# Cross-attention and experts: relayout issued per part, a new order of work on every engine, and the first layernorm's normalisation on ScalarE

**Profiler page.** The page is one execution under the profiler, slowest core; times in us unless marked ns, Lnnn a source line. Parts: engine busy times, 40 slices in busy tenths (PEclk is TensorE's granted clock), DMA queues, the critical chain, the costliest instruction groups (busy, mean ns, idle before and its releaser), DMA issues.

```text
span 478.0 us, 12247 instructions
## 1 busy us (share of the span) xinstructions
PE 396.3 (83%) x3588; PEld 308.3 (64%) x3588; DVE 353.0 (74%) x937; ACT 278.4 (58%) x565; POOL 286.1 (60%) x488
## 2 busy tenths in 40 slices
PE   0564888999999998999999999999888995269940
PEld 0451665778767776777778778777665764258830
DVE  6224565988987897989899998989684845359860
ACT  2341467877867785868787787877664672012200
POOL 4565383765666676667768676776651434407773
PEclk9875799999998998999999999999897999569995
DMA  6169765426361635354363725427271231085321
GB/s 197 50 177 333 159 233 149 119 86 181 91 199 51 204 85 165 92 158 133 113 163 109 218 74 173 119 83 191 56 202 48 91 97 58 20 268 157 103 95 62
DMA packets 59786, 64.10 MB, mean 134 GB/s; under 512 B 6531, under 2 KB 56677, under 8 KB 59618
## 3 DMA queue, kind: packets, MB, share of 16 engines
q1 hardware_dynamic: 54690, 51.01, 38.6%
q0 software_dynamic: 4224, 12.08, 6.9%
q10 hardware_dynamic: 832, 0.53, 0.4%
HBM read 21.59 MB, written 16.93 MB: 81 GB/s over the span
## 4 chain that ended last, share of the span: by engine, by line
PE 50%; SPq 12%; issue 10%; DVE 9%; DMA 8%; POOL 7%; ACT 1%; POOLq 1%; DVEq 0%; ACTq 0%
PE bank L996 13%; SPq L348 10%; PE bank L1043 10%; PE bank L1027 9%; PE bank L1013 9%; PE bank L987 5%; DMA qs<-nm_rows 4%; DVE g_y L957 2%; DVE mx L770 2%; PE bank L1121 2%; DMA out<-ks,g_tok 2%; POOL parts L484 1%; DVE ks L963 1%; POOL out L577 1%; PE bank L1215 1%
## 5 line engine op out<-in xcount | busy, mean ns | idle before, releaser
L770 DVE TENSOR_REDUCE mx<-bank 128x2 f32<-128x512 f32 x256 | 166.3, 685 | 49.3 <-PE bank L1027 47.2
L600 ACT ACTIVATE probs<-bank 128x512 f32<-128x512 f32 x256 | 145.5, 596 | 62.1 <-PE bank L1013 60.9
L1013 PE MATMUL bank<-qs,ks 102*128 102x256 bf16 x512 | 99.9, 278 | 12.7 <-DMA qs<-nm_rows 11.6
L1027 PE MATMUL bank<-ks,qs 99*128 99x256 bf16 x512 | 102.2, 283 | 8.2 <-issue 5.9
L1043 PE MATMUL bank<-probs,v_sb 128*32 128x256 f32 x1024 | 72.0, 401 | 0.0
L1013 PEld LDWEIGHTS bank<-qs,ks 102*128 102x128 bf16 x512 | 43.8, 100 | 40.6 <-issue 18.2
L1027 PEld LDWEIGHTS bank<-ks,qs 99*128 99x128 bf16 x512 | 43.4, 99 | 33.0 <-issue 13.9
L477 POOL TENSOR_TENSOR qk<-qk,parts 128x512 f32<-128x512 f32 x32 | 37.3, 1166 | 19.0 <-ACT parts L646 19.0
L484 POOL TENSOR_TENSOR parts<-qk,parts 128x512 bf16<-128x512 f32 x32 | 37.2, 1162 | 17.8 <-ACT parts L652 17.7
L577 POOL DMA_INDIRECT out<-ks,g_tok x32 | 32.2, 1008 | 22.3 <-DVE ks L963 13.4
L996 PE MATMUL bank<-cT,g_rows 128*128 128x256 f32 x192 | 30.6, 316 | 15.8 <-POOL cT L462 15.8
(11 more groups left out here) (109 smaller groups left out, 727.8 us busy)
## 6 DMA issues: line engine op xcount, KB each, us to landing
ks<-parts SPq DMA_DIRECT2D x96, 128.0 KB, 2.4
qs<-parts SPq DMA_DIRECT2D x96, 128.0 KB, 2.7
slots_d<-weT POOLq DMA_DIRECT2D x8, 520.0 KB, 6.9
g_rows<-slots_d SPq DMA_DIRECT2D x8, 520.0 KB, 5.3
x_sb<-in_x SPq DMA_DIRECT2D x16, 256.0 KB, 3.5
c_sb<-in_ctx SPq DMA_DIRECT2D x16, 256.0 KB, 3.3
xr<-in_x SPq DMA_DIRECT2D x16, 256.0 KB, 3.1
out<-rows SPq DMA_DIRECT2D x16, 256.0 KB, 2.3
```

The lines of the kernel that those rows point to most:

```text
L600: a.activation(probs[:, n % PROBS], P2[n % 2][:, :], ACT.Exp, scale=SCALE).then_inc(exp_done, 1)
L770: v.tensor_reduce(mx[:, h // HH, :, h % HH], P1[h % 2][:, :].rearrange("p (q t) -> p q t", q=TC), AX.X, ALU.max, negate=True).then_inc(max ...
L1013: r = t_.matmul(P2[n % 2][:, j * S:(j + 1) * S], ks[0:KROWS, slot, h, c * P:(c + 1) * P], qs[0:KROWS, slot, h, :], start=True, stop=True)
L1027: r = t_.matmul(P1[h % 2][:, q * S:(q + 1) * S], qs[0:XROW, s, h, q * P:(q + 1) * P], ks[0:XROW, s, h, :], start=True, stop=True)
```

**Timings so far.**

| what | before |
|---|---|
| time, median of 3 runs | 475.18 us (475.17 to 477.11) |
| the profiled execution: its time, and its span | 479.86 us, 478.0 us |
| TensorE matmul busy | 396.3 us (83%) |
| VectorE busy | 353.0 us (74%) |
| ScalarE busy | 278.4 us (58%) |
| GpSimd busy | 286.1 us (60%) |
| granted clock of TensorE, mean | 0.918 |
| normalisation on VectorE (L785) | 32 operations, 21.5 us |
| copies of parts to `ks` and `qs` (L348) | 96 each, 128 KB, 2.4 and 2.7 us to landing |

**Task.**

```python
x = x + xattn(layernorm(x), ctx, ctx, mask, Wq, bq, Wk, bk, Wv, bv, Wo, bo)
x = x + ffn(layernorm(x), wg, W, b)

def layernorm(x):          # over the features
    return (x - mean(x)) / sqrt(var(x) + 1e-5)

def xattn(query, key, value, mask, ...):
    q, k, v = split_heads(query @ Wq + bq), split_heads(key @ Wk + bk), split_heads(value @ Wv + bv)
    logits = einsum('bhqd,bhkd->bhqk', q, k) / sqrt(16) + mask * -1e9
    return merge_heads(softmax(logits) @ v) @ Wo + bo

def ffn(x, wg, W, b):      # top-1 routing, 512 places for each expert
    ...
```

**Modification.** The relayout of Q and K is called per part (0 high, 1 middle, 2 low), each waiting for its own part alone, and the calls stand between SyncE's other transfers. The order of calls is new on every engine, with some calls in another turn, and the tasks are spread anew over three PSUM banks. The first layernorm's normalisation moves from VectorE to ScalarE as x * rstd + (-mean * rstd), for which GpSimd makes two more small operations.

```diff
-        rs1 = sb("rs1", [P, 2, TC])
+        rs1 = sb("rs1", [P, 4, TC])
...
-        BANK = {"R": 2, "V": 0, "C2T": 1, "MTb": 0, "X2T": 2, "NT": 1, "K": 0,
-                "XT": 2, "L": 0, "O": 1, "MTa": 2, "C1T": 0, "Q": 1}
+        BANK = {"V": 0, "C1T": 2, "MTb": 1, "R": 0, "C2T": 1, "X2T": 2, "XT": 2,
+                "NT": 1, "K": 0, "L": 2, "MTa": 1, "O": 0, "Q": 1}
...
-        STAGE = {"R": -3, "V": 0, "C2T": -1, "MTb": 0, "X2T": -2, "NT": -1, "K": 3,
-                 "XT": 3, "L": -3, "O": -1, "MTa": 1, "C1T": 0, "Q": 3}
+        STAGE = {"V": 0, "C1T": -1, "MTb": 0, "R": -3, "C2T": -1, "X2T": -2, "XT": 3,
+                 "NT": -1, "K": 3, "L": -3, "MTa": 1, "O": -1, "Q": 3}
...
-                def relayout(task, st):
+                def relayout(task, part, st):
...
-                        wait(sp, split_done[task], i + st + 1)
+                        wait(sp, (high_done, mid_done, split_done)[part][task], i + st + 1)
...
                         for n, pair in enumerate(PAIRS):
-                            sp.dma_start((qs, ks)[side][n:TERM:len(PAIRS), s],
-                                         parts[:, side, pair[side]]).then_inc(stack_landed[side][s], 16)
+                            if pair[side] == part:
+                                sp.dma_start((qs, ks)[side][n:TERM:len(PAIRS), s],
+                                             parts[:, side, part]).then_inc(stack_landed[side][s], 16)
...
# SyncE's order
-                relayout("Q", 0)
+                load_x(3)
                 load_c(3)
+                negmax_rows(1, -2)
+                relayout("K", 1, 0)
+                relayout("Q", 0, 0)
+                load_residual(-1)
+                relayout("K", 2, 0)
+                relayout("Q", 1, 0)
                 negmax_rows(0, -1)
-                load_residual(0)
-                load_x(3)
-                negmax_rows(1, -1)
-                relayout("K", 1)
+                relayout("Q", 2, 0)
+                relayout("K", 0, 1)
+                mask_row(1)
                 store(-3)
-                mask_row(1)
...
# GpSimd: rstd1, and its order
                         g.tensor_scalar(rs1[:, 0], mv1[:, :, 1], EPS, None, ALU.add).then_inc(rs1_chain, 1)
-                        pool.wait_ge(rs1_chain, 2 * b + 1)
+                        g.tensor_scalar(rs1[:, 2], mv1[:, :, 0], -1.0, None, ALU.mult).then_inc(rs1_chain, 1)
+                        pool.wait_ge(rs1_chain, 4 * b + 2)
                         apart(pool)
                         g.tensor_tensor(rs1[:, 1], rs1[:, 0], expo[:, :], ALU.pow).then_inc(rs1_chain, 1)
+                        pool.wait_ge(rs1_chain, 4 * b + 3)
+                        apart(pool)
+                        g.tensor_tensor(rs1[:, 3], rs1[:, 2], rs1[:, 1], ALU.mult).then_inc(rs1_chain, 1)
...
+                rest_part("K", 2)
+                rstd2(-2)
+                negmax_parts(1, 0)
                 rstd1(3)
                 context_parts(3)
+                rest_part("Q", 2)
                 low_part("K", 2)
-                residual(-1)
-                rest_part("Q", 2)
+                residual(0)
+                negmax_parts(0, 1)
                 low_part("Q", 2)
-                negmax_parts(0, 1)
+                xnT_low(3)
                 token_and_seen(-3)
-                xnT_low(3)
-                rest_part("K", 3)
                 scatter(-3)
-                rstd2(-1)
-                negmax_parts(1, 1)
...
# ScalarE
+                def normalise1(st):
+                    if has(st, i, known):
+                        act.wait_ge(rs1_chain, 4 * (i + st + 1))
+                        wait(act, made["XT"], i + st)
+                        for t in range(TC):
+                            r = a.activation(xn[:, t], x_sb[:, slot_of(slot, st), t], ACT.Identity,
+                                             scale=rs1[:, 1, t:t + 1], bias=rs1[:, 3, t:t + 1])
+                        r.then_inc(xn_ready, 1)
...
# VectorE
-                def normalise1(st):
-                    if has(st, i, known):
-                        dve.wait_ge(rs1_chain, 2 * (i + st + 1))
-                        wait(dve, made["XT"], i + st)
-                        for t in range(TC):
-                            r = v.tensor_scalar(xn[:, t], x_sb[:, slot_of(slot, st), t], mv1[:, t, 0:1],
-                                                rs1[:, 1, t:t + 1], ALU.subtract, ALU.mult)
-                        r.then_inc(xn_ready, 1)
```

More of the change, by code:

```diff
@@ L681, in expert_exp @@
                         a.activation(le[:, :, :], ld[:, :, :], ACT.Exp).then_inc(le_ready, 1)
-                mid_part("K", 2)
+                high_part("Q", 2)
                 probabilities(0)
-                projected("Q", 2)
                 probabilities(1)
+                values(0)
                 sums_evac(1, -1)
                 probabilities(2)
-                high_part("Q", 2)
-                values(0)
+                negmax_evac(1, 0)
                 probabilities(3)
+                normalise1(3)
                 probabilities(4)
-                negmax_evac(1, 0)
+                x2T_evac(-2)
                 probabilities(5)
-                x2T_evac(-2)
+                mid_part("Q", 2)
                 probabilities(6)
+                xnT_evac(3)
+                probabilities(7)
                 anT_high(-1)
-                probabilities(7)
-                mid_part("Q", 2)
                 expert_exp(-3)
-                projected("K", 3)
+                xnT_high(3)
                 probabilities(8)
                 probabilities(9)
-                xnT_evac(3)
-                sums_evac(0, 0)
+                projected("K", 3)
                 probabilities(10)
                 probabilities(11)
-                xnT_high(3)
                 negmax_evac(0, 1)
+                sums_evac(0, 0)
                 probabilities(12)
+                high_part("K", 3)
                 probabilities(13)
-                high_part("K", 3)
+                projected("Q", 3)
                 probabilities(14)
                 probabilities(15)
+                mid_part("K", 3)
                 if known == -2:
@@ L776, in statistics1 @@
                         dve.wait_ge(x_landed[s], 16 * rnd(st))
-                        wait(dve, rs1_chain, 2 * (i + st) - 1)
+                        wait(dve, rs1_chain, 4 * (i + st) - 2)
                         statistics(x_sb[:, s], st1, mv1, ln1_chain, i + st)
-                def normalise1(st):
-                    if has(st, i, known):
-                        dve.wait_ge(rs1_chain, 2 * (i + st + 1))
-                        wait(dve, made["XT"], i + st)
-                        for t in range(TC):
-                            r = v.tensor_scalar(xn[:, t], x_sb[:, slot_of(slot, st), t], mv1[:, t, 0:1],
-                                                rs1[:, 1, t:t + 1], ALU.subtract, ALU.mult)
-                        r.then_inc(xn_ready, 1)
                 def softmax_rows(half, st):
@@ L886, in turn @@
                 statistics1(3)
-                top_expert(-3)
[L888 to L897, removed]
+                maximum(0)
+                normalise2(-2)
+                maximum(1)
+                maximum(2)
+                softmax_rows(0, -1)
+                maximum(3)
+                maximum(4)
+                softmax_rows(1, -1)
+                maximum(5)
+                top_expert(-3)
                 maximum(6)
                 maximum(7)
+                one_hot(-3)
                 anT_low(-1)
@@ L910, in turn @@
                 maximum(14)
-                softmax_rows(0, 0)
                 maximum(15)
@@ L1137, in locations @@
                         r.then_inc(made["L"], 1)
-                router(-3)
+                values(0)
                 by_key(0)
@@ L1145, in turn @@
                 by_query(1)
+                sums_T(0, -1)
                 by_key(2)
-                values(0)
                 by_query(2)
                 by_key(3)
+                negmax(1, 0)
+                router(-3)
                 by_query(3)
+                by_key(4)
+                by_query(4)
                 sums_T(1, -1)
-                by_key(4)
-                negmax(1, 0)
                 x2_T(-2)
-                by_query(4)
                 by_key(5)
@@ L1160, in turn @@
                 by_key(6)
-                attention_T(-1)
                 by_query(6)
+                x_T(3)
                 by_key(7)
                 by_query(7)
+                attention_T(-1)
                 keys(3)
                 by_key(8)
-                x_T(3)
                 by_query(8)
@@ L1175, in turn @@
                 by_query(10)
+                negmax(0, 1)
                 by_key(11)
@@ L1178, in turn @@
                 output(-1)
-                negmax(0, 1)
                 by_key(12)
@@ L1183, in turn @@
                 by_query(13)
-                sums_T(0, 0)
+                queries(3)
```

(1 more changed line is left out.)

**Outcome.** Change in run time: -3.7%.

The changed kernel took 457.58 us (median of 4 runs, 455.46 to 460.94) against 475.18 us before: a ratio of 0.963, with a 95% interval from 0.956 to 0.970. The profiled execution took 460.94 us, the slowest of the four, with a span of 459.2 us against 478.0. (The profiled execution of the kernel before, 479.86 us, was also above its median, by 4.7 us, so the traces differ by a little more than the medians.)

What follows compares the result with a forecast made beforehand. The prediction took TensorE to bound the steady turns, with only its interruptions to be won. It summed 475.2 - 11 (interruptions) + 2 (ScalarE's order) = 466 us, with a range from 459 to 478 us.

Steps and rivals of the forecast that it cites:

- the term for the interruptions: TensorE's stalled stretches: waits for row maxima plus matmuls missing at a lowered clock, about 11 us recoverable, an estimate.
- 2 us lost: ScalarE, in order: two activations that wait for GpSimd stand before the exponentials that free score banks; 2 us taken back.
- Nearly all of the waits for the maxima go: TensorE between 95 and 385 us: nearly all of 8.2 us in six waits for rows of maxima should go.
- The matmuls of a turn are the same, so a steady turn gains nothing: Steady turns: TensorE is the limit, busy for all of 240 to 270 us, its matmuls the same after the change.
- The move of the normalisation wins nothing by itself: 21.5 us leave VectorE, some 20 us arrive on ScalarE, about 1.2 us per turn; neither engine bounds a steady turn.
- The way to end slower: ScalarE's normalisation waits for GpSimd; sixteen turns each stall a microsecond, clock dips: about 485 us; slower by over 0.5%: 0.17.
- The start: Start and tail of the kernel: nothing was counted for them.

**Why the prediction was right in its cause and too small in its size.**

The change issues the copies of Q and K per part between SyncE's other transfers, moves the first layernorm's normalisation from VectorE to ScalarE, and orders every engine's calls anew. The forecast was 466 us, with a range from 459 to 478, for a kernel that took 475.18 us; the change brought 457.58 us, a ratio of 0.963 (0.956 to 0.970). The direction was right; the time fell below the range, 8.4 us under the forecast. About half of the miss is the term for the interruptions: 11 us were forecast, and with SyncE's part alone the median fell by 15.0 us. The rest is what was put on top of it, 2 us lost, where the median fell by another 2.6 us (not clear of the noise between runs).

**The main cause of the gain is SyncE's queue.** Before, the row maxima that TensorE needs for a batch's scores were issued behind up to twelve copies of parts at 0.64 us each. With SyncE's part of the change alone, and all other engines as before, the kernel took 460.16 us, 0.967 of the kernel before. With that part alone put back to the old order, and all else changed, it took 479.17 us, 1.006. The second run does not price the queue by itself: of the 18.6 us by which its trace is longer than that of the changed kernel, 10.2 us lie ahead of the first exponential, 8.3 us of them in one wait for the maxima, and 7.6 us between the first and the last. In that middle part the new orders of the other engines, with SyncE's old, need 322.2 us where the kernel before needs 336.5 us. So the two parts of the change overlap in what they win, and their gains do not add up.

**"Nearly all of the waits for the maxima go": right.** They were 11.6 us in the kernel before (3.1 us from 60 to 95 us, 8.2 us from 95 to 385 us, 0.3 us later), 1.2 us with SyncE's part alone, and 0.2 us in the whole change.

**"About 11 us are recoverable": the term that was mis-sized.** It measured 15.0 us in the medians (475.18 to 460.16 us) and some 18 us in the two traces, of which that of the kernel before was a long execution (479.86 us). Between the first and the last exponential 336.5 us became 318.3 us with SyncE's part alone: 10.4 us less of idle time on TensorE, and 8.5 us from 17 us that it no longer spent at the lower clock level, 1.2 instead of 2.4 GHz. The trace of before allowed this sum: the stretches from 120 to 150, 180 to 210 and 330 to 360 us had 273, 274 and 251 matmuls, where the fullest one had 309, which is already 129 matmuls or 12.5 us by that measure, without the stalls from 60 to 95 and after 360 us. I had worked out one stretch (5.6 us) and put the sum without showing its terms.

**"The matmuls of a turn are the same, so a steady turn gains nothing": wrong.** TensorE counted as busy for all of 240 to 270 us before and after, but from 240 to 330 us it ran 908 matmuls before and 926 after. The turn fell from 21.07 to 20.77 us. It stayed at 21.03 us with SyncE's part alone and was 20.83 us with all but SyncE's part changed, so this came from the new orders together with the move; which single place in them brings it was not separated. A busy share of 100% did not mean that a turn could not be shorter. The Trainium skill says this of matmul busy time in "Trainium Kernel Development and Optimization", section "Performance Expectations": it is a poor measure of the distance from the limit, because matmuls are pipelined. By that rule this trace agrees: 90.00 us busy of 90 us with 926 matmuls, and 89.70 us busy with 908.

**"The move of the normalisation wins nothing by itself, and costs about 2 us through ScalarE": wrong in the changed kernel.** With the normalisation put back on VectorE in one piece, after the fourth maximum, the changed kernel took 471.62 us, 0.989 of before instead of 0.963, and its turn was 21.67 us; with its two halves apart, 466.77 us, 0.981 and 21.13 us. VectorE was already 93% busy in the full turns of the kernel before (83.8 of 90 us), and with the normalisation put back its timeline shows no gap from the third maximum of a turn almost to the last, so that the 1.7 us put in there reached TensorE, which waits for each maximum before it reuses the bank. That VectorE does not bound a turn was said without a number for its free time; it had 7% there, about 1.5 us of a turn. Of the 1.7 us about 1 us was VectorE held up beside a GpSimd operation, for undisturbed the two halves took 0.4 us each; with the halves apart they took 1.2 us. No place on VectorE was found that costs nothing in the new order, but only two were tried.

**The way to end slower, a stall in every turn because the normalisation on ScalarE waits for GpSimd's longer chain, did not come in the change, and where a stall came it took another path.** With SyncE's part and the move together in the old orders the kernel took 0.980 of before, against 0.967 without the move. The normalisation did not wait there. GpSimd's two extra operations came ahead of its work on the rest of Q and made that 0.79 us later; in the turn read, ScalarE waited 1.16 us for it, freed K's bank late, and TensorE waited about 0.9 us in each of nine turns. The clock did not dip: it was granted in full (1.00) from 100 to 360 us. The new orders avoid this wait. So the move pays only with them: the three steps measured 0.967 (SyncE), 0.980 (with the move), 0.963 (with the new orders as well). The interval of the last, 0.956 to 0.970, overlaps that of the first, 0.959 to 0.974, so whether the whole change is faster than SyncE's part alone stays open; between the exponentials it is, by 314.6 us to 318.3 us, but its first exponential comes 5.4 us later (60.7 against 55.3 us), and the spans of the two profiled executions are 459.2 and 457.6 us. **The start, put at nothing without a reason,** moved by -2.9 us with SyncE's part alone and by +2.5 us in the whole change.

**What to carry to other kernels.**

An engine that issues transfers in order is a queue in which a small transfer pays for everything ahead of it: look in the chain of waits for trains of issues, let copies go as soon as their own part is ready, and put the small, urgent one into the gaps. In the new orders both halves were needed: the urgent transfer first, but the copies unsplit, gave 487.33 us. Price a stall as the wait plus half of the time at the lower clock that follows it, summed over all the stretches. To judge one part of a change, put it in alone and also take it out alone, and look in both traces where the time lies: here the first showed 18.2 us less in the middle, and the second 18.6 us more in all, but more than half of it at the start. Before you call a move between engines free, look at the busiest part of a turn on both, not at the mean share, and expect the answer to change with the order around it.

**What the runs showed of the hardware.**

The issue of a transfer is not small beside the transfer when there are many: one copy of 128 KB held SyncE for 0.64 us and landed 2.4 to 2.7 us after its issue, and the twelve copies of a stall, with the three transfers among them, held it for 9.6 us. The Trainium skill, "DMA: Bandwidth & Descriptors", section "Issuing engines are not separate DMA queues", calls the sequencer's time for a transfer "usually small relative to the DMA itself". For one copy the trace has about a quarter; for the train of twelve copies and three others it was the longest part of the delay, longer than the 4.93 us that the maxima took to land. How much of those 4.93 us was itself due to the copies ahead was not separated.

In the attention part of the kernel before, the waits for the maxima at 142, 187, 338 and 361 us (1.15, 1.34, 1.25 and 3.55 us) each went with a fall to the lower clock (granted 0.83, 0.89, 0.83 and 0.77 in the stretches of 10 or 15 us around them). The short ones at 120 and 210 us (0.4 us) did not, but neither did those at 69 and 80 us (1.1 and 2.0 us). In the run with SyncE's part and the move in the old orders, nine waits of 0.7 to 1.2 us went without any fall: the granted clock was 1.00 from 100 to 360 us. So the length of a wait alone does not tell whether the clock falls.

The same tensor_scalar of 128x256 f32 took VectorE 0.40 us at some times and up to 1.45 us at others. In the run with the normalisation back on VectorE in one piece, the second of the two took 1.24 to 1.25 us in every full turn, beside a GpSimd tensor_tensor of 1.2 us that ran at that time (the two timeline rows at 232.68 and 233.00 us). ScalarE's form of it took 583 to 600 ns every time:

```profile
L619 ACT ACTIVATE xn<-x_sb,rs x32: 583/585/600, 12.3 to 310.1; 128x256 f32<-128x256 f32 x32
```

Against this, on VectorE in the kernel before from 180 to 360 us (shortest, median, longest in ns):

```profile
L785 DVE TENSOR_SCALAR xn<-x_sb,mv,rs x14: 400/404/1324, 198.4 to 325.4; 128x256 f32<-128x256 f32 x14
```

The four traces that have the normalisation on VectorE hold 128 of these operations. In 86 a GpSimd operation ran at the start (or began within 0.02 us of it) and went on for more than 0.06 us, and each of the 86 ended 0.145 to 0.157 us after that GpSimd operation did. The other 42 took 0.397 to 0.406 us. So the length follows the end of GpSimd's operation, whatever its own start.

The Trainium skill, "SBUF — State Buffer", section "Who interferes with whom", states that VectorE's tensor_scalar can enter a mode that takes a port pair shared with GpSimd, that whoever comes second is blocked until the other has finished, and that ScalarE never waits in this way. The traces agree with the blocking, by the 86 ends, and with the last, by ScalarE's even times. That it is the port pair that blocks is the Trainium skill's statement; the traces show the timing alone, and no run took the GpSimd operation away.
